# One exponential and four products for a pair's reciprocals, with a few steps of the schedule moved

### What is the reference?

```python
xn  = layernorm(x)                                   # 32 x 2048 x 1024
q, k, v = split(xn @ w_in.T)                         # 16 heads of 64
s   = q @ k.T / 8 + slope[h] * (qi - kj + 512)       # blocks of 512 queries, own and previous 512 keys
p   = softmax(where(0 <= qi - kj + 512 <= 512, s, -inf))
att = (p @ v) @ w_out.T
xq  = clip(round(xn / xs), -128, 127); xs = max(abs(xn)) / 127        # per row
ffn = (xq @ weight_q.T) * xs * weight_scale + bias
out = x + att + ffn
```

### Which lines change?

ACT computes the reciprocals with one exponential of 128x256 in place of four of 64x256, and rcp has half its columns. DVE multiplies in four products of 64x256, each with its reciprocals read from the partitions on which the sums stand. In block 0 the logarithm and exponential come one step later, after the next step's score tile, and the product three steps after PE's work in place of two; the group V(1, 3) of block 0 moves from slot 3 to slot 4. From block 2 on the maxima of the rows (XN_AMAX) are taken one step earlier, and the four DMA transposes of the next block's rows are issued at four places, slots 2 to 5, in place of together at step 4 of slot 5.

```diff
+NORM_AFTER_0 = 3
 PLAN_0:
-    [("V", 1, 2), ("K", 4, 0), ("Q", 4, 0), ("V", 1, 3), None],
-    [("K", 5, 0), ("Q", 5, 0), None, None, None],
+    [("V", 1, 2), ("K", 4, 0), ("Q", 4, 0), None, None],
+    [("K", 5, 0), ("Q", 5, 0), None, ("V", 1, 3), None],
...
-XN_AMAX = {(1, 4): 0, (2, 4): 1, (3, 4): 2, (4, 4): 3}
-XN_TURN_DMA = (5, 4)
+XN_AMAX = {(1, 3): 0, (2, 3): 1, (3, 3): 2, (4, 3): 3}
+XN_TURN_DMA = {(2, 0): (0,), (3, 0): (1,), (4, 0): (2,), (5, 0): (3,)}
...
-SECOND_TURN = (4, 1)
+SECOND_TURN = {(4, 1): (0, 1, 2, 3)}
...
-        rcp = sb("rcp", [128, 512], F32)
+        rcp = sb("rcp", [128, 256], F32)
...
-                for r0 in (0, 64):
-                    for q0 in (0, 64):
-                        m = act.activation(out=rcp[r0:r0 + 64, 4 * q0:4 * q0 + 256], in_=logs[q0:q0 + 64, :],
-                                           func=AF.Exp, scale=-1.0)
-                m.then_inc(sems["RC"], 1)
+                act.activation(out=rcp[:, :], in_=logs[:, :], func=AF.Exp, scale=-1.0).then_inc(sems["RC"], 1)
...
-                if b in pv_at:
+                if b in pv_at and pv_at[b][0] > 0:
                     sums(*pv_at[b])
+                if b - 1 in pv_at and pv_at[b - 1][0] == 0:
+                    sums(*pv_at[b - 1])
...
-                dve.tensor_tensor(out=ofm[t % 2][:, 512 * p:512 * (p + 1)], in0=oo[:, :], in1=rcp[:, :], op=ALU.mult
-                                  ).then_inc(sems["NM"], 1)
+                for r0 in (0, 64):
+                    for q0 in (0, 64):
+                        m = dve.tensor_tensor(out=ofm[t % 2][r0:r0 + 64, 512 * p + 4 * q0:512 * p + 4 * q0 + 256],
+                                              in0=oo[r0:r0 + 64, 4 * q0:4 * q0 + 256], in1=rcp[q0:q0 + 64, :], op=ALU.mult)
+                m.then_inc(sems["NM"], 1)
...
-                if b - NORM_AFTER in pv_at:
+                if b - NORM_AFTER in pv_at and pv_at[b - NORM_AFTER][0] > 0:
                     normalise(*pv_at[b - NORM_AFTER])
+                if b - NORM_AFTER_0 in pv_at and pv_at[b - NORM_AFTER_0][0] == 0:
+                    normalise(*pv_at[b - NORM_AFTER_0])
...
-            def turn_rows(t):
-                for tc in range(4):
+            def turn_rows(t, tiles):
+                for tc in tiles:
...
-                if 0 < t + 1 < NT and at == (SECOND_TURN if t == 0 else XN_TURN_DMA):
-                    turn_rows(t + 1)
+                if 0 < t + 1 < NT:
+                    turn_rows(t + 1, (SECOND_TURN if t == 0 else XN_TURN_DMA).get(at, ()))
```

### Where does the old version spend its time?

One profiled execution on the slowest core, in us unless ns is written; L12 is line 12 of the kernel. 1 busy time (PEld: TensorE's weight loads), 2 busy tenths in 40 slices (PEclk: granted clock), 3 DMA queues, 4 the chain that ended last, 5 costly groups with the idle time before them and its releaser, 6 DMA issues.

```text
span 1550.1 us, 49061 instructions; the slowest of 8 cores (1542.5 to 1550.1 us)
## 1 busy us (share of the span) xinstructions
PE 1518.6 (98%) x18076; PEld 736.0 (47%) x18076; DVE 871.6 (56%) x1592; ACT 1099.9 (71%) x2382; POOL 831.0 (54%) x1234
## 2 busy tenths in 40 slices
PE   6899999999999999999999999999999999999999
PEld 3344444444444444444444544445444444444444
DVE  4647547466474655646456474564746556475374
ACT  5667777777656787777755777777775577778773
POOL 5327646356565654555546463564636645555264
PEclk9999999999999999999999999999999999999999
DMA  9996734636464373643746446353454736437342
GB/s 180 208 202 172 188 105 137 152 119 136 131 151 143 105 185 96 145 130 104 185 104 166 123 137 148 120 139 116 131 155 126 184 98 144 126 109 186 95 97 76
DMA packets 208930, 215.23 MB, mean 139 GB/s; under 512 B 139820, under 2 KB 140332, under 8 KB 208184
## 3 DMA queue, kind: packets, MB, share of 16 engines
q1 hardware_dynamic: 203512, 197.41, 47.9%
q0 software_dynamic: 5184, 14.68, 5.6%
HBM read 153.32 MB, written 37.75 MB: 123 GB/s over the span
## 4 chain that ended last, share of the span: by engine, by line
PE 97%; ACT 1%; issue 1%; DMA 0%; DVE 0%; POOL 0%; DVEq 0%; SPq 0%; ACTq 0%; POOLq 0%
PE dn L593 48%; PE dn L590 24%; PE oo L635 8%; PE sc L551 8%; PE de L626 5%; PE sc L536 4%; ACT p L681 0%; DMA xpre<-x 0%; ACT rcp L727 0%; PE sc L606 0%; PE dn L603 0%; POOL wq_sb L922 0%; DVE u L814 0%; ACT xn L733 0%; ACT logs L723 0%
## 5 line engine op out<-in xcount | busy, mean ns | idle before, releaser
L681 ACT ACTIVATE p<-sc,kbias_sb 128x256 bf16<-128x256 f32 (+3 forms) x1392 | 603.2, 522 | 249.8 <-PE sc L551 247.5
L840 DVE TENSOR_TENSOR p<-p,tri_sb 128x512 bf16<-128x512 bf16 (+1 forms) x608 | 274.0, 451 | 126.4 <-ACT p L693 117.5
L935 POOL TENSOR_TENSOR u<-u,xres 128x256 f32<-128x256 f32 x240 | 170.5, 731 | 269.1 <-DVE u L814 269.0
L593 PE MATMUL dn<-xnfm,wqk 128*128 128x512 bf16 x960 | 225.2, 381 | 3.8 <-DVE u L799 1.9
L590 PE MATMUL dn<-xnfm,wqk 128*32 128x512 bf16 x3840 | 227.5, 379 | 1.2 <-issue 1.2
L727 ACT ACTIVATE rcp<-logs 64x256 f32<-64x256 f32 x512 | 212.5, 415 | 16.2
L593 PE MATMUL dn<-wq_sb,xqfm 128*128 128x512 bf16 x840 | 198.6, 380 | 0.0
L693 ACT ACTIVATE p<-sc 128x1024 bf16<-128x1024 f32 (+3 forms) x152 | 145.4, 960 | 51.2 <-PE sc L536 51.0
L593 PE MATMUL dn<-wv_sb,xnfm 128*128 128x512 bf16 x744 | 176.2, 380 | 0.0
L771 DVE CAST k<-dn 128x512 bf16<-128x512 f32 x96 | 66.4, 691 | 179.8 <-PE dn L590 116.2
L814 DVE TENSOR_TENSOR u<-dn,u 128x512 f32<-128x512 f32 x124 | 85.8, 692 | 140.6 <-PE dn L590 95.9
(11 more groups left out here) (91 smaller groups left out, 1856.2 us busy)
## 6 DMA issues: line engine op xcount, KB each, us to landing
wqk<-w2bf SPq DMA_DIRECT2D x224, 256.0 KB, 3.3
xres<-x SPq DMA_DIRECT2D x64, 512.0 KB, 5.4
xpre<-x SPq DMA_DIRECT2D x62, 512.0 KB, 4.6
out<-u SPq DMA_DIRECT2D x124, 256.0 KB, 2.5
wqk<-w POOLq DMA_DIRECT2D x16, 256.0 KB, 8.0
w2bf<-wqk SPq DMA_DIRECT2D x16, 256.0 KB, 6.6
wq_sb<-w POOLq DMA_DIRECT2D x8, 256.0 KB, 11.1
wv_sb<-wv POOLq DMA_DIRECT2D x2, 1024.0 KB, 15.6
```

The costliest lines, as they stand in the source:

```text
L593: m = pe.matmul(out=dn[g % 2][:, :], lhsT=lhs, rhs=rhs, start=(k == 0), stop=(k == 7))
L681: m = act.activation(out=pbuf[b % NPB][:, 512 * hp + c0:512 * hp + c1], in_=sc[b % 2][:, 512 * hp + c0:512 * hp + c1], func=AF.Exp, bias=k ...
L840: dve.tensor_tensor(out=pt, in0=pt, in1=m, op=ALU.mult).then_inc(sems["MK"], 1)
L935: pool.tensor_tensor(out=u[:, 256 * q:256 * q + 256], in0=u[:, 256 * q:256 * q + 256], in1=buf[:, 512 * half + 256 * q:512 * half + 256 * ...
```

### How fast was the old version?

| what | value |
|---|---|
| median of 3 runs | 1549.92 us (1549.57 to 1552.54) |
| profiled execution | 1551.72 us, span of its slowest core 1550.1 us |
| spans of the 8 cores | 1542.5 to 1550.1 us |
| PE busy | 1518.6 us (98%) |
| ACT busy | 1099.9 us (71%) |
| DVE busy | 871.6 us (56%) |
| POOL (GpSimd) busy | 831.0 us (54%) |
| PE busy from 40 to 80 us | 34.8 of 40 us, granted clock 0.91 |
| PE busy from 80 to 120 us | 38.9 of 40 us, granted clock 1.00 |
| PE busy from 120 to 160 us | 37.7 of 40 us, granted clock 0.96 |
| PE busy from 160 to 400 us | 240.0 of 240 us, granted clock 1.00 |
| DMA share from 40 to 120 us | about 1 |

### What did the forecast say?

TensorE, busy 98% of the span, was taken to bound the kernel. The sum was 1549.9 - 6.5 (block 0) + 1 (loads) + 1.5 (new waits), about 1546 us; predicted 1546.0, range 1541.0 to 1552.5 us.

### Faster or slower?

About level: a run takes 0.21% more time than it did.

The changed kernel took 1555.2 us (median of 20 runs) where the kernel before took 1552.09 us in the same session: slower by 0.21%, ratio 1.0021 with a 95% interval from 1.0013 to 1.0028.

A forecast was written before the change was run, and what follows sets the result against it.

The forecast's parts named there:

- most of ScalarE's waits in block 0 would go: Block 0: most of TensorE's 6.7 us of waits for ScalarE's exponentials of scores was expected to go.
- TensorE would gain 6.5 us in block 0: Block 0: later sums, shorter reciprocal and moved V(1, 3) recover about 6.5 of 8.6 us, waits plus lower clock.
- V(1, 3), moved into the old hole, would help: Block 0: V(1, 3) moved into the 2.91 us wait before 69.56 us, counted within the 6.5 us gain.
- The size of the four products: VectorE, each pair: four products cost about 1.67 us, 1.0 us more, 126 us in all; busy share 56% to 64%.
- I allow 1.5 us of new PE waits: TensorE, whole program: 1.5 us allowed for new waits, as bank copies behind a product come up to 1 us later.
- 1 us would come back as longer waits on loads in block 1: Block 1: DMA is at a share of about 1 until 120 us, so 1 us taken off the gain.
- the maxima, moved ahead, return some slack: VectorE: maxima moved off steps where they followed a product return some slack to late bank copies; no size given.
- spread transposes are worth nothing on TensorE's path: The four DMA transposes, issued at separate places, were expected to gain TensorE's path nothing.
- The way to the other side: Late PSUM copies: 0.5 us waits at two products in each of 15 blocks, 15 us, about 1558 us; slower 0.16.

### Why was the prediction wrong?

The forecast was 1546.0 us, 0.25% faster; the kernel became 0.21% slower, 1555.2 us against 1552.09 us, above the stated range. The main cause is the normalisation on VectorE. Four products of 64x256 hold it for 1.72 us a pair where one of 128x512 took 0.68 us, VectorE works in program order, and the copies, masks and products on which TensorE waits are ready that much later. With the four products turned back into one product and four exponentials, and all else of the change kept, the kernel took 1545.8 us where the kernel before took 1550.9 us in the same session (ratio on record 0.9947, 0.991 to 0.9983), and the median core's span fell from 1548.0 us in the full change to 1542.1 us. With the products alone put into the kernel before it took 1559.0 us (ratio on record 1.0039, 1.0001 to 1.0077).

The step that failed is the pricing of VectorE's longer work where TensorE waits for it. The forecast's sum gave block 0 a gain of 6.5 us and allowed 1.5 us of new waits for the whole program. In the profiled executions block 0 gained 1.4 us, blocks 2 to 14 lost 1.6 us and the end lost 1.8 us. The larger miss, 5.1 us, is in block 0, where VectorE's late copies took the gain.

- That most of ScalarE's waits in block 0 would go: right. They fell from 6.7 us to 1.5 us on the slowest core (6.7 to 7.4 before and 1.5 to 2.4 after over the cores). ScalarE lost 166 us of work, against 159 us forecast.
- That TensorE would gain 6.5 us in block 0, from later sums, a shorter reciprocal and the moved group V(1, 3): wrong. Block 0 went from 72.4 to 71.0 us only. Its longest wait, 2.91 us for ScalarE, became one of 3.75 us for a late copy of Q by VectorE, and TensorE's granted clock, which was 0.50 (1.2 GHz) from 69.5 to 72.0 us behind the old wait and 0.65 on average over the 16 matmuls after that, fell behind this one too (0.74 on average, and 4.87 us for 16 matmuls that take 3.63 us elsewhere). With one product and four exponentials block 0 took 67.1 us, 5.3 us less than before, so nearly all of the forecast gain was there, and it came from the moved schedule without the shorter reciprocal. With the shorter reciprocal and four products alone block 0 took 69.4 us, 3.0 us less than before. Each part gained by itself, and together they gained less than either: the forecast counted the relief of ScalarE and didn't follow VectorE's order at the same place.
- That V(1, 3), moved into the old hole, would help: wrong beside the products. It took away matmuls that would have run while VectorE caught up. With the group back in its old slot block 0 took 69.1 us, 1.9 us less than in the full change, and the kernel took 1552.1 us. What is left of the moves in block 0 then, the sums and product one step later, made little: 69.1 us against 69.4 us with the products alone.
- The size of the four products: about right, 1.67 us forecast and 1.72 us measured, 128 us in all against 126 us; VectorE's busy share 64% forecast and 66% measured.
- "I allow 1.5 us of new PE waits": too little. Over the slowest core TensorE waited 5.2 us for copies of Q in the later blocks: 0.18 us in nearly every block, and 0.84 us with another 0.16 to 0.50 us in the first block of the second, third and fourth sequence. Two waits at the end grew from 0.49 to 1.36 us and from none to 1.13 us, and the stretch from block 15 to the end from 121.8 to 123.6 us. The sum had no term for the end at all, though the last pair's product stands directly ahead of the output projection there.
- That 1 us would come back as longer waits on loads in block 1: not settled. The stretch went from 92.6 to 93.0 us, and before it differed from core to core by 7 us.
- That the maxima, moved ahead, return some slack: right, and worth more than was thought. With the products alone, so with the maxima in their old place, TensorE waited twice a block, 0.30 and 0.29 us, and blocks 2 to 14 took 1237.6 us; in the full change 1231.7 us, before 1230.1 us. That the difference is the maxima follows by elimination: of the two things moved in these blocks, the transposes put back together left the waits as they were.
- That spread transposes are worth nothing on TensorE's path: nearly. Issued together again, the waits on VectorE kept their sizes and the kernel took 1555.6 us (ratio on record 1.002, 0.9984 to 1.0055). But waits of TensorE for the transposed rows in blocks 2 to 14, 0.2 to 1.9 us on two to five of eight cores, stand in all three kernels that issue them together and in none of the three that spread them.
- The way to the other side, late PSUM copies in every block: the right mechanism with too large a size. It forecast two waits of 0.5 us a block, 15 us; with the maxima in their old place there were two of 0.3 us, and in the full change one of 0.18 us in most blocks.

From block 2 to 14 the full change lost 1.6 us by the median core, less than its 3.8 to 5.2 us of waits for Q's copies, because smaller waits of before went away there: 0.4 to 1.9 us for the transposed rows on five cores and 0.9 to 1.9 us for another of VectorE's copies out of PSUM (u) on three. A part that the profile puts down to nothing it shows differs from core to core in every kernel.

### What carries over to other kernels?

When work moves from an engine with slack to another with slack, its price isn't told by the share of busy time, which rose here to 66% only: look at what stands in program order behind the longer instruction, at the places first where the bounding engine already waits (here the first block) or has nothing left to do meanwhile (here the end). Splitting an instruction into four to save another engine three paid a fixed cost three more times on the new engine here, about 0.46 us a pair. Where a change has several parts, the scheduling parts can be a gain by themselves; time them without the part that moves work. Parts that each gain alone can lose together: in block 0 the schedule alone gained 5.3 us, the trade of exponentials for products alone 3.0 us, and both 1.4 us.

### What did the runs show that was not expected?

- The time of a VectorE product hangs on its columns and not on its rows: 128x512 took 682 ns, 128x256 took 418 ns, 64x256 took 420 ns. Worked out from the first two, which are different products, 256 columns cost 264 ns and about 154 ns are left (418 - 264), so by this estimate the four products pay some 0.46 us more of that and 0.53 us more for columns, since each covers half of the rows. The Trainium skill, "VectorE: DVE Perf Modes", in its section on the TRN2 errata, puts the measured fixed term of a copy within SBUF at about 150 cycles of a 0.96 GHz clock, by estimate 156 ns. These rows agree, though the products read PSUM.
- ScalarE is alike: 64x256 took 415 ns and 128x256 took 417 ns, so one exponential over all rows costs what each of the four did.
- The moved schedule with the old normalisation was faster than the kernel before, 1545.8 us against 1550.9 us, by more than the whole forecast gain of the change. TensorE's granted clock averaged 0.999 to 1.0 on every core of its profiled execution, against 0.997 to 0.998 before.
- Where the next block's rows are transposed mattered a little after all: TensorE's waits for the transposed rows in blocks 2 to 14, 0.2 to 1.9 us on two to five cores of each kernel that issues the four transposes together, stood on no core of the kernels that spread them.
